# Row sums of the gathered expert outputs on GpSimd instead of VectorE, two per slot

**Profile.** How to read it: one execution, slowest core, us unless ns; L and a number is a source line. 1 busy time by engine, 2 the same in 40 slices (tenths; PEclk the granted TensorE clock), 3 DMA queues, 4 the chain that set the end, 5 groups by cost and what they waited for, 6 DMA issues and landing times.

```text
span 578.6 us, 11090 instructions
## 1 busy us (share of the span) xinstructions
PE 499.4 (86%) x3338; PEld 438.1 (76%) x3338; DVE 457.4 (79%) x1391; ACT 355.0 (61%) x909; POOL 316.9 (55%) x298
## 2 busy tenths in 40 slices
PE   0699979999899999995659999999899999588894
PEld 0488757878788898994449999999899998346673
DVE  4779956976879888856598889899989886769774
ACT  2344546343456675763247877878688889666643
POOL 2538671114358887315777787788577773363100
PEclk9989998999899999996598999999999999989997
DMA  8144444322363657745720100100000000000000
GB/s 277 39 125 127 131 152 119 87 55 64 106 185 111 198 141 212 163 128 146 281 56 19 29 19 19 29 18 2 2 1 2 2 2 2 0 1 10 10 28 27
DMA packets 27960, 45.24 MB, mean 78 GB/s; under 512 B 5696, under 2 KB 18848, under 8 KB 27264
## 3 DMA queue, kind: packets, MB, share of 16 engines
q1 hardware_dynamic: 21056, 28.15, 15.9%
q0 software_dynamic: 3792, 10.74, 7.7%
q10 hardware_dynamic: 3056, 5.65, 3.0%
HBM read 34.63 MB, written 8.85 MB: 75 GB/s over the span
## 4 chain that ended last, share of the span: by engine, by line
PE 52%; DVE 25%; issue 8%; ACT 6%; DMA 4%; POOL 4%; SPq 0%; DVEq 0%; ACTq 0%; POOLq 0%
PE bank L420 9%; PE bank L1079 8%; PE bank L422 8%; PE bank L421 8%; PE bank L1521 5%; PE bank L1281 2%; PE bank L1283 2%; PE bank L1282 2%; DVE pT_lo L1580 2%; DVE sc L2091 1%; ACT pr L955 1%; PE bank L1476 1%; DVE X L1632 1%; DMA seg<-seg_dram 1%; DVE yk L2025 1%
## 5 line engine op out<-in xcount | busy, mean ns | idle before, releaser
L589 POOL DMA_INDIRECT inb<-rows_kept,row_of x47 | 46.9, 999 | 36.7 <-PE bank L1079 18.8
L955 ACT ACTIVATE pr<-sc,smin 128x256 f32<-128x256 f32 x128 | 63.3, 503 | 0.0
L666 POOL TENSOR_TENSOR Q_lo<-Q,Q_hi 128x512 fp32r<-128x512 f32 x32 | 41.5, 1296 | 22.6 <-ACT Q_hi L700 22.1
L2091 DVE CUSTOM_DVE_ANT_0 sc<-bank,bias 128x256 f32<-128x256 f32 x128 | 46.4, 418 | 0.0
L653 POOL TENSOR_TENSOR pr<-pr,srec 128x512 f32<-128x512 f32 x32 | 33.3, 1041 | 21.6 <-DVE srec L2098 21.6
L1580 DVE TENSOR_TENSOR pT_lo<-bank,pT_hi 128x512 fp32r<-128x512 f32 x64 | 41.1, 683 | 5.0 <-ACT pT_hi L700 5.0
L700 ACT ACTIVATE pT_hi<-bank 128x512 fp32r<-128x512 f32 x64 | 35.0, 595 | 13.6 <-PE bank L1079 13.3
L660 POOL TENSOR_TENSOR Q<-Q,rot 128x512 f32<-128x512 f32 x32 | 41.1, 1285 | 0.0
L617 POOL DMA_INDIRECT yk<-slots_y,slot x32 | 33.3, 1039 | 13.8 <-issue 5.8
L1079 PE MATMUL bank<-const,pr 128*128 128x128 f32 x256 | 34.8, 279 | 6.5 <-POOL pr L653 6.5
L547 POOL TENSOR_TENSOR Wd<-wd_raw,Wd 128x512 fp32r<-128x512 f32 x13 | 16.8, 1292 | 43.1 <-ACT Wd L747 43.1
(11 more groups left out here) (347 smaller groups left out, 1949.2 us busy)
## 6 DMA issues: line engine op xcount, KB each, us to landing
slots_y<-yb SPq DMA_DIRECT2D x47, 128.0 KB, 2.4
wg_raw<-gate_up_dram SPq DMA_DIRECT2D x22, 256.0 KB, 2.8
bw<-bits_dram ACTq DMA_DIRECT2D x3, 1024.0 KB, 6.3
wd_raw<-down_dram SPq DMA_DIRECT2D x16, 128.0 KB, 2.1
wo<-wo_dram SPq DMA_DIRECT2D x2, 1024.0 KB, 6.8
wd_raw<-down_dram SPq DMA_DIRECT2D x30, 64.0 KB, 2.2
gu_raw<-gate_up_dram SPq DMA_DIRECT2D x6, 256.0 KB, 3.6
X<-x_dram SPq DMA_DIRECT2D x2, 512.0 KB, 6.6
```

The lines of the kernel that those rows point to most:

```text
L589: pool.indirect_dma_start(inb[:, j % NIN, :], None, rows_d, bass.IndirectOffsetOnAxis(row_of[:, j:j + 1], 0)).then_inc(slots_in[j % NIN], 16)
L666: pool.tensor_tensor(Q_lo[:, i % 2, :], Q[:, i % 2, :], Q_hi[:, i % 2, :].bitcast(F32), ALU.subtract).then_inc(queries_low_g, 1)
L955: e = act.activation(pr[:, i % 2, z, :], sc[:, i % 2, z, :], ACT.Exp, bias=smin[:, i % 2, z:z + 1], scale=-1.0, accum_out=ssum[:, i % 2, z ...
L2091: dve.tensor_tensor_reduce(sc[:, r, z, :], bank[2 + h][:, u * S:(u + 1) * S], bias[:, TB * b_ + u, :], 1.0, 3.0e38, ALU.add, ALU.min, smin ...
```

**Timings so far.**

| | before |
|---|---|
| median of three runs | 580.24 us |
| profiled execution | 580.38 us, span 578.6 us |
| busy share of the span | PE 86%, VectorE (DVE) 79%, ScalarE (ACT) 61%, GpSimd (POOL) 55% |
| 319 to 331 us | PE 12.00 of 12.00 us busy, DVE 9.57, POOL 9.16 |
| 331 to 343 us | PE 11.31 of 12.00 us busy, DVE 10.68, POOL 8.95 |
| 343 to 355 us | PE 11.08 of 12.00 us busy, DVE 11.42, POOL 9.55 |
| 403 to 415 us | PE 9.80 of 12.00 us busy, DVE 11.04, POOL 6.86 |
| GpSimd in the attention, mean of one | Q_lo 1296 ns, Q 1285 ns, pr 1041 ns, gather 1071 ns, rstd 614 ns |
| longest waits of GpSimd, 283 to 480 us | Q_lo for ACT Q_hi 22.1 us (21 times), pr for DVE srec 17.0 us (25 times) |

**Reference program.**

```python
    # second step: experts
    top_vals, top_idx = jax.lax.top_k(probs, K)            # K = 4
    comb = jnp.zeros((N, E), h.dtype).at[jnp.arange(N)[:, None], top_idx].add(top_vals)
    y = jnp.einsum('eni,eih->enh', jax.nn.silu(g) * u, w_down)
    routed = jnp.einsum('enh,ne->nh', y, comb)
    return (routed + sg * shared).reshape(orig)
...
    # third step: attention with 16 heads, queries from layernorm(x), keys from ctx
    scores = (jnp.einsum('bhqd,bkhd->bhqk', q_nope, k_nope) + jnp.einsum('bhqr,bkr->bhqk', q_rope, k_rope)) * scale
    scores = jnp.where(good[:, None, :, :], scores, NEG)
    attn = jax.nn.softmax(scores, axis=-1)
    out = jnp.einsum('bhqk,bkhd->bqhd', attn, v).reshape(b, lq, H * HD)
    return out @ W_o
...
    # fourth step: activations quantised to 8 bits for each token, on layernorm(x)
    scale = qb / jnp.clip(jnp.max(jnp.abs(x), axis=-1, keepdims=True), EPS)
    xq = jnp.clip(jnp.round(x * scale), -qb, qb - 1) / scale
...
    x = x + _L0_ffn_ref(_layernorm(x), ...)
    x = x + _L1_xattn_ref(_layernorm(x), ctx_2048, ...)
    x = x + _L1_ffn_ref(_layernorm(x), ...)
```

**Patch.** The three additions of tiles 2 to 7 leave VectorE for GpSimd (`add_rows`), each in a slot that `ADD_ROWS` names: all three of tile 2 in slot 0 and of tile 3 in slot 1, for the others the 128x512 addition in one slot and the two 128x256 additions in the next. VectorE keeps the moments in the slots of `COMBINE`, behind a wait for the third addition. Tile 5 moves from slot 10 to slot 11, and the quantisation of tiles 0 to 3 from slots 17, 18, 25, 26 to 18, 24, 26, 27. Tiles 0 and 1 stay with `combine` on VectorE.

```diff
-        COMBINE = {1: 2, 2: 3, 8: 4, 10: 5, 16: 6, 19: 7}
+        ADD_ROWS = {0: ((2, 0), (2, 1), (2, 2)), 1: ((3, 0), (3, 1), (3, 2)), 6: ((4, 0),), 7: ((4, 1), (4, 2)), 9: ((5, 0),),
+                    10: ((5, 1), (5, 2)), 14: ((6, 0),), 15: ((6, 1), (6, 2)), 17: ((7, 0),), 18: ((7, 1), (7, 2))}
+        COMBINE = {1: 2, 2: 3, 8: 4, 11: 5, 16: 6, 19: 7}
         MOMENTS = {14: 0, 15: 1, 22: 2, 23: 3, 29: 4, 30: 5}
-        QUANTISE = {17: 0, 18: 1, 25: 2, 26: 3, 31: 4, 32: 5}
+        QUANTISE = {18: 0, 24: 1, 26: 2, 27: 3, 31: 4, 32: 5}
...
+            def add_rows(t, step):
+
+                r, n = t % 2, 3 * (t - TB) + step
+                if step == 0:
+                    pool.wait_ge(gathered[r], 16 * TOPK * (t // 2 + 1))
+                    ins = pool.tensor_tensor(yk[:, r, 0:2, :], yk[:, r, 0:2, :], yk[:, r, 2:4, :], ALU.add)
+                elif step == 1:
+                    pool.wait_ge(rows_added_g, n)
+                    ins = pool.tensor_tensor(yk[:, r, 0, :], yk[:, r, 0, :], yk[:, r, 1, :], ALU.add)
+                else:
+                    pool.wait_ge(rows_added_g, n)
+                    ins = pool.tensor_tensor(X[:, t, :], X[:, t, :], yk[:, r, 0, :], ALU.add)
+                ins.then_inc(rows_added_g, 1)
+
+            pool.wait_ge(x_shared_v, NT)
             for i in range(SLOTS):
...
                 if i - 1 in COMBINE:
                     power2(COMBINE[i - 1])
+                for t, step in ADD_ROWS.get(i, ()):
+                    add_rows(t, step)
                 if i in FETCH:
                     gather(*FETCH[i])
...
                 if i in COMBINE:
-                    combine(COMBINE[i])
+                    dve.wait_ge(rows_added_g, 3 * (COMBINE[i] - TB + 1))
                     moments3(COMBINE[i])
```

More of the change, by code:

```diff
@@ L303, in build @@
              "values_p values_high_a values_low_v outputs_p x_after3_v").split()]
-        (signs_a, x_scaled_v, x_rounded, xq_turned_p, xq_copied_a, diagonal_v, bit_scaled_v,
+        (signs_a, rows_added_g, x_scaled_v, x_rounded, xq_turned_p, xq_copied_a, diagonal_v, bit_scaled_v,
          bit_low_g, transform_p, transform_copied_a, butterfly_v,
@@ L308, in build @@
          x_after4_v, stored) = [sem(n) for n in (
-             "signs_a x_scaled_v x_rounded xq_turned_p xq_copied_a diagonal_v bit_scaled_v "
+             "signs_a rows_added_g x_scaled_v x_rounded xq_turned_p xq_copied_a diagonal_v bit_scaled_v "
              "bit_low_g transform_p transform_copied_a butterfly_v feature_scale_v "
```

**Estimate beforehand.** TensorE was taken to set the pace of undisturbed slots, VectorE that of slots with a combine. Terms -1.8, -3.3, +1.5 and +0.5 sum to -3.1 us, stretched additions make it -3.7: 576.5 us, range 572 to 582.

**Effect.** The kernel now needs 0.64% less time.

The changed kernel takes 577.14 us (median of 21 runs, 571.66 to 582.37), the kernel before 580.24 us (median of 21, 577.59 to 583.58). The ratio is 0.9936, 95% interval 0.9915 to 0.9958, which is 3.7 us: clear of noise and under 1%. It leaves out three runs of the change (580.77 to 582.37 us), the ones more than 1.5% above its fastest, and none of the kernel before; with all 21 of each the means are 577.2 and 580.2 us and the gain is 3.0 us. The profiled execution took 575.07 us, with a span of 573.3 us.

What follows compares the result with a forecast made beforehand.

Steps and rivals of the forecast that it cites:

- The main cause: Slots with a combine: VectorE, first in the chain of masks and inverses, falls behind; the change takes 1.8 us a tile off it.
- The slots in which a tile is combined: Slots 8 to 12 were counted at -1.8 us and slots 16 to 20 at -3.3 us.
- The second term: Slots 16 to 20: -3.3 us from 27.2 us, where TensorE's pace would need some 23.5 us.
- The quantisation: Slots 16 to 20: its moving out was counted within the -3.3 us, without a size of its own.
- GpSimd as the new limit: Slots with a gather: GpSimd's 4.8 us of work becomes 6.1 us with an addition, 6.7 us with a reciprocal root.
- slots 6, 7, 14 and 15: Four slots undisturbed before the change, forecast to pay +1.5 us together.
- The way to the other side: Ten slots with additions: GpSimd delays query low halves and probabilities by 0.5 us more each, giving 583 us; no chance stated.
- The start: Slots 0 to 3: 5.2 us of GpSimd additions ahead of the queries' low halves eat the gain, +0.5 us.
- The estimate of an addition: On GpSimd: about 1.3 us for the 128x512 addition, half for each 128x256 one, 2.6 us a tile.
- Stretched additions: VectorE's stretched additions also go, taking the forecast gain from -3.1 to -3.7 us.

**Why the prediction was right, and where its terms were off.**

In this part slots 8 to 12 means from the start of slot 8 to the start of slot 12. The forecast was 576.5 us (572 to 582), a gain of 3.7 us and most likely within 1%; the measured 577.14 us and ratio 0.9936 agree. The main cause is the one named: VectorE, relieved of the additions of tiles 4 to 7, no longer falls behind in the slots of the loop where they stood (8, 10, 16 and 19; tile 5 is in slot 11 after). GpSimd, whose work follows VectorE's inverses of the sums, waited 1.85, 2.07, 1.56 and 2.69 us for them at the ends of those slots before, and 0.21, 0.22, 0 and 0 us after. With only those four tiles' additions put back on VectorE the kernel took 582.3 us, 1.0046 of the time before, and slots 8 to 21 took 82.2 us instead of 76.5 us, at the same granted clock of 1.00. The work that was moved besides (tile 5 to slot 11, quantisation to later slots) is not the cause: alone it measured 1.0007.

The slots in which a tile is combined. Counted: -1.8 us in slots 8 to 12 and -3.3 us in slots 16 to 20. Measured: 24.97 to 22.87 us (-2.1) and 27.18 to 22.61 us (-4.6). The second term was undersized by 1.3 us. It took TensorE's pace as 23.5 us; the kernel with the additions left out took 22.60 us there, with TensorE busy in all 22.60, and the changed kernel came to 22.61, since GpSimd issues no gathers in slots 17 to 20 and its additions cost nothing. The quantisation is 0.8 us of the miss: with it back in slots 17 and 18 the stretch took 23.38 us, near the 23.5. These are VectorE's instructions in slot 19 of the kernel before:

```profile
401.01 0.42 DVE L1580 TENSOR_TENSOR o_lo<-bank,o_hi 128x256 fp32r<-128x256 f32 x1
401.35 1.22 DVE L2025 TENSOR_TENSOR yk<-yk 128x512 f32<-128x512 f32 x1
402.61 0.58 DVE L2026 TENSOR_TENSOR yk<-yk 128x256 f32<-128x256 f32 x1
403.23 0.50 DVE L2027 TENSOR_TENSOR X<-X,yk 128x256 f32<-128x256 f32 x1
...
404.53 1.09 DVE L1591 TENSOR_SCALAR hn<-X,mv,rstd 128x256 f32<-128x256 f32 x1
405.53 1.27 DVE L1580 TENSOR_TENSOR pT_lo<-bank,pT_hi 128x512 fp32r<-128x512 f32 x2
```

and of the changed kernel:

```profile
397.32 0.42 DVE L1599 TENSOR_TENSOR o_lo<-bank,o_hi 128x256 fp32r<-128x256 f32 x1
397.66 0.42 DVE L1606 BATCH_NORM_STATS2 stats<-X 128x6 f32<-128x256 f32 x1
...
398.41 0.64 DVE L1610 TENSOR_SCALAR hn<-X,mv,rstd 128x256 f32<-128x256 f32 x1
398.97 1.27 DVE L1599 TENSOR_TENSOR pT_lo<-bank,pT_hi 128x512 fp32r<-128x512 f32 x2
```

From the low half of the outputs to the low halves of the probabilities 1.65 us pass (397.32 to 398.97); before they were 4.52 us (401.01 to 405.53), with the three additions between them and a normalisation of 1.09 us that now takes 0.64. The difference is 2.87 us, and the slot went from 8.40 to 5.52 us, 2.88 less.

GpSimd as the new limit. The prediction added up 6.1 us for a slot with a gather and an addition and 6.7 us with a reciprocal root too. Measured: 6.19 us for slot 10, and with a root 6.57 for slot 9 and 6.77 for slot 15. That step held. But a long slot was not always time lost: slots 8 and 11 shrank to 5.06 and 5.05 us, so that slots 8 to 12 took only 0.16 us more than with the additions left out, 22.71 us. Long slots stood beside short ones, so one slot's length alone does not price an addition. For slots 6, 7, 14 and 15, +1.5 us had been counted; slots 6 and 14 did not change, slot 7 grew by 0.67 and slot 15 by 1.22 us, together 1.9 us. The way to the other side, with 0.5 us more than counted lost in each of the ten slots with additions and a time of 583 us, did not come: against the kernel without them, the additions in the eight later slots cost 2.0 us together.

The start. The forecast was +0.5 us, for 5.2 us of additions on GpSimd ahead of the low halves of the queries; they took 5.5 us. Slots 0 to 3 went from 15.98 to 17.05 us, +1.07, twice the forecast, but slots 3 and 4 gave 0.81 us back, 12.57 to 11.76, which the prediction did not count. From the start of slot 0 to that of slot 5 the changed kernel took 28.81 us, against 28.55 us before, 27.93 with only tile 5 and the quantisation moved, and 27.74 with tiles 2 and 3 back on VectorE. These three have the same work in those slots, so the cost of the start is 0.3 to 1.1 us by the trace that is taken as the base. The last two had the lower granted clock in slots 0 to 3 (0.82 against 0.90), so the clock is not what made the changed kernel longer than they are. The waits of the changed kernel from 286 to 311 us (total, times, longest) name the new owner:

```profile
PE bank L422 <- POOL Q_lo L668: 5.4, 2, 3.7
...
PE bank L1098 <- POOL pr L655: 2.4, 1, 2.4
DVE rot L2097 <- POOL Q_lo L668: 2.1, 2, 1.6
DVE stats L1606 <- POOL X L682: 1.7, 2, 1.4
```

and of the kernel before, in the same window:

```profile
PE bank L1079 <- POOL pr L653: 4.4, 1, 4.4
...
PE bank L420 <- DVE Q L2080: 2.4, 1, 2.4
```

After the change TensorE waited 5.4 us for the low half of the queries, which GpSimd makes only after the additions; before, its matmuls had no such wait, but 2.4 us for VectorE's queries and 4.4 us for GpSimd's probabilities, of which 2.4 are left. So the waits changed owner more than length: 6.8 us before, 7.8 after. The sign was right and the forecast lies inside what the traces allow. The estimate of an addition was low: the 128x256 ones were taken as half of the 128x512 one, 0.65 us, and took 0.73. The start is also where the additions cost most on any engine: left out altogether, slots 0 to 3 took 13.35 us.

The quantisation. The prediction credited part of the later gain to its moving out. With the quantisation back in its old slots, slots 16 to 21 took 29.86 against 29.05 us, so it is worth 0.8 us beside a gain of 4.6 in those slots. Tile 5 and the quantisation moved alone gave 0.55 us there and lost 0.84 us in slots 8 to 12, where a combine in slot 11 made that slot 8.03 us long.

Stretched additions. Without this term the prediction's sum was -3.1 us (-1.8, -3.3, +1.5, +0.5). A further -0.6 us was counted because VectorE's additions, lengthened when GpSimd works, would go. This step does not hold: the gain had been taken from the lengths of the slots before, 25.0 and 27.2 us, and these already contain the lengthened additions (for tiles 4 to 7 about 1.0 us, nearly all in slots 10 and 19), so the term counts the same time twice. It brought the forecast from 577.1 to 576.5 us; both lie beside the measured 577.14, and that the forecast also meets the 3.7 us of the ratio is luck.

What the loop did, term by term, is -2.10 (slots 8 to 12), -4.57 (16 to 20), +1.88 (slots 6, 7, 14 and 15), +1.07 (0 to 3), -0.81 (3 and 4, not counted) and +0.28 (12 and 13, not counted; the kernel with only tile 5 and the quantisation moved has as much), together -4.25 us against the -3.1 counted. The loop gained 1.1 us more than the terms say, mostly in slots 16 to 20, and in the times of whole runs this is blurred by the parts outside the loop.

**What to carry to other kernels.**

In a software pipeline ask what each engine's whole work is in each slot: moving 1.8 us a tile off the engine that falls behind gave 5.7 us for four tiles here (slots 8 to 21, 82.2 against 76.5 us), 1.4 us a tile, though the other engine needs 2.8 us for it. It gave most, 2.9 us, in a slot where the other engine had room, and less where that engine has a gather and a root as well and its own work then sets the slot's length (6.6 to 6.8 us). Keep such a move out of the pipeline's first slots, where nothing is ahead of the consumers: here that part cost 0.3 to 1.1 us of the 5.7 us that the later slots gained. Take a gain either from the lengths of the slots or from the instructions in them, and not from both. When the time outside the changed part varies by several microseconds between executions, date the slots by an instruction that comes once in each and compare those.

**What the runs showed of the hardware.**

An addition of VectorE with both inputs in SBUF was stretched by GpSimd's work far more than its mean of 0.92 us lets one think. In the kernel before, the 128x512 addition at the start of VectorE's slot 2 took 1.84 us against 0.68 us undisturbed:

```profile
297.95 1.84 DVE L2025 TENSOR_TENSOR yk<-yk 128x512 f32<-128x512 f32 x1
297.95 1.28 POOL L660 TENSOR_TENSOR Q<-Q,rot 128x512 f32<-128x512 f32 x1
...
299.20 1.02 POOL L542 TENSOR_TENSOR rstd<-vare,mhalf 128x1 f32<-128x1 f32 x1
...
299.82 0.42 DVE L2026 TENSOR_TENSOR yk<-yk 128x256 f32<-128x256 f32 x1
```

The size goes with how long the addition ran beside GpSimd's query sum, an addition of two inputs in SBUF too:

| 128x512 addition of VectorE | beside the query sum | took |
|---|---|---|
| before, slots 8 and 16 | 0.13, 0.12 us | 0.68, 0.68 us |
| before, slot 10 | 0.34 us | 0.90 us |
| only tile 5 and the quantisation moved, slot 19 | 0.51 us | 1.05 us |
| before, slot 19 | 0.67 us | 1.22 us |
| before, and with tiles 2 and 3 back on VectorE, slot 2 | 1.28 us | 1.84 us |

It grew by all of the shared time but about 0.1 us, as if it stood still meanwhile, while the query sum kept its 1.28 us. A gather beside it did not lengthen it (0.68 us with 0.40 us of a gather in slot 16). GpSimd was not always spared: the reciprocal root at 299.20 us took 1.02 us beside it, and 0.59 in slot 16 beside no addition. The Trainium skill's page "GPSIMD Engine Reference", section "1. Specifications", says that GpSimd shares its SBUF interfaces with VectorE and that VectorE's instructions with two SBUF inputs contend. These runs agree with it; VectorE's operations with one input in PSUM kept 0.68 to 0.69 us beside the same work of GpSimd (the rotation at 301.50 us of the kernel before, with GpSimd's low half from 301.60 us on). With one whole tile read from SBUF it is not settled: the normalisation of slot 19 took 1.09 us before, at 404.53 us, where GpSimd was at the low half of the queries from 404.20 us on, and 0.64 us after, at 398.41 us, where GpSimd's scaling of `xr` began behind it, at 398.43 us.
